# Layer 1 attention values in 32-column tiles of the TensorE array, leaky ReLU as one activation, and a rebuilt instruction order

### What does this kernel compute?

```python
def _L0(x, adj, weight, w_ih, w_hh, b_ih, b_hh):      # gated recurrence, three steps
    h = x
    for i in range(3):
        m = einsum('bnd,de->bne', h, weight[i])
        aggr = einsum('bst,bsd->btd', A, m)
        h = _gru_cell(aggr, h, w_ih, w_hh, b_ih, b_hh)
    return h

def _L1(x, G, proj_kernel, proj_bias, attn_fst, attn_snd):   # 8 heads of 32 features
    h = (x @ proj_kernel + proj_bias).reshape(b, n, 8, 32)
    lf = einsum('bnhc,hc->bnh', h, attn_fst)
    ls = einsum('bnhc,hc->bnh', h, attn_snd)
    logit = leaky_relu(lf[:, :, None, :] + ls[:, None, :, :], negative_slope=0.2)
    logit = where(G[..., None] == 1, logit, NEG_INF)
    attn = softmax(logit, axis=2)
    return einsum('bijh,bjhc->bihc', attn, h).reshape(b, n, 256)

def _L2(x, adj, W, a): ...      # one head, softmax over axis 1, elu at the end
def _L3(h, adj, W, a): ...      # one head, softmax over the last axis

x = layernorm(x + L0(x)); x = layernorm(x + L1(x)); x = layernorm(x + L2(x)); x = layernorm(x + L3(x))
```

### What does the change do?

- Layer 1's product of probabilities and values, A, becomes two contents. O takes the head's 32 value columns as the stationary operand and the transposed probabilities (128 columns) as the moving one, and writes 32 partitions and 128 columns; four heads lie above one another in a bank's partitions. VectorE copies the result to `below`, and A transposes it back with two transposes.
- The column of ones is gone. The softmax's sum comes from `accum_out` of the exponential on ScalarE, in each of 128 instructions that had none.
- Leaky ReLU was a scaled copy on ScalarE and a minimum on VectorE, with the sign turned; it is now one `Prelu` activation, in all three attention layers. PSUM is free after it, and VectorE only takes the maximum.
- The filling products use the bfloat16 identity (except the first lot), at another assumed length and share.
- The scheduler's durations and biases are new, so the order of all engines is another one.

```diff
--- before.py
+++ after.py
@@ -57,9 +57,9 @@
 
 
 
-    first = [("X", 0), ("X", 1), ("Y", 0), ("X", 2), ("Y", 1), ("A", 0), ("X", 3), ("Y", 2), ("Y", 3), ("A", 1)]
+    first = [("X", 0), ("X", 1), ("Y", 0), ("X", 2), ("Y", 1), ("O", 0), ("X", 3), ("A", 0), ("Y", 2), ("Y", 3), ("O", 1), ("A", 1)]
     if n == 1:
-        first = [("X", 0), ("X", 1), ("Y", 0), ("Y", 1), ("A", 0)]
+        first = [("X", 0), ("X", 1), ("Y", 0), ("Y", 1), ("O", 0), ("A", 0)]
     start = [("T", 0)] + [("P", g) for g in range(n)] + [("R", 0)]
     return ([(1, *c) for c in start + first] + [(2, *c) for c in start + [("X", 0), ("A", 0)]]
             + [(3, *c) for c in start + [("X", 0), ("Y", 0), ("A", 0)]])
@@ -103,12 +103,13 @@
 WAKE = {("act", "dve"): -38, ("act", "pe"): 28, ("act", "pool"): -20, ("dve", "act"): -62, ("dve", "pe"): 66, ("dve", "pool"): -35,
         ("pool", "act"): -115, ("pool", "dve"): -116, ("pool", "pe"): -60, ("sp", "pe"): 50}
 WINDOW = 50
-FILL = 0.7
+FILL = 0.9
+SMALL_PRODUCT = 56
 IDLE_PRODUCT = 213
 IDENT_READY = 1600
 
-LEAN = [[266837, 266837, 266837], [6451, 6451, 6451], [31895, 31895, 31895], [25523, 25523, 25523], [12278, 12278, 12278], [7484, 7484, 7484], [89381, 89381, 89381], [11169, 11169, 11169], [6555, 6555, 6555]]
-PAIR_LEAN = [0, 0, 0, 0, 0, 0, 0, 0]
+LEAN = [[0, 0, -1916], [-8558, -433, 0], [0, -125, 9694], [0, 0, -11476], [-980, 0, 79], [-1891, 3038, 0], [0, 0, 0], [0, 353, -2979], [-8566, 0, 0]]
+PAIR_LEAN = [0, 0, 22294, 0, 0, 0, -30423, -17457]
 LOADS = (["wT_0", "wih_0", "wih_1", "wih_2", "xT_0", "vectors", "whh_0", "whh_1", "whh_2", "x_0", "adj_0", "xT_1", "x_1", "adj_1", "wT_1", "wT_2", "bias1"]
          + [f"{m}_{p}" for p in (2, 3) for m in ("xT", "x", "adj")] + ["p1", "p1T", "p2", "p2T", "p3", "p3T"]
          + [f"{m}_{p}" for p in range(4, PAIRS) for m in ("xT", "x", "adj")])
@@ -286,12 +287,16 @@
                 deps += [of("dve", "negs", p), att("act", (layer, "R", 0))]
             if kind == "Y":
                 deps += [att("act", (layer, "X", u), 1)]
-            if kind == "A" and layer != 2:
-                deps += [att("act", (layer, "Y", 2 * u + 1 if layer == 1 else 0))]
+            if kind == "O":
+                deps += [att("act", (layer, "Y", 2 * u + 1))]
+            if kind == "A" and layer == 1:
+                deps += [att("dve", (layer, "O", u))]
+            if kind == "A" and layer == 3:
+                deps += [att("act", (layer, "Y", 0))]
             if kind == "A" and layer == 2:
                 deps += [att("dve", (2, "X", 0), 2)]
             spent = {"T": cost(0, 218), "P": 748 if layer == 1 else 718, "R": cost(20, 56), "X": 690 if layer == 1 else cost(20, 168),
-                     "Y": 436 if layer == 1 else cost(0, 109), "A": 1792 if layer == 1 else cost(0, 432)}[kind]
+                     "Y": 436 if layer == 1 else cost(0, 109), "O": 660, "A": 218 if layer == 1 else cost(0, 432)}[kind]
             task("pe", part, spent, *deps)
             drain[b] = me("dve")
             if kind == "T":
@@ -310,15 +315,17 @@
                 drain[b] = me("act")
             elif kind == "X" and layer == 1:
                 task("act", part, 478, me("pe"))
-                task("dve", part, 1330, me("act"))
-                drain[b] = of("dve", *part, lag=LAT - 730)
-                task("act", name(1), 1172, me("dve"))
+                task("dve", part, 600, me("act"))
+                drain[b] = me("act")
+                task("act", name(1), 1172 + 4 * 93, me("dve"))
             elif kind == "X":
                 task("act", part, cost(50, 107), me("pe"))
-                task("dve", part, cost(260, 270), me("act"))
-                drain[b] = of("dve", *part, lag=LAT - 60 - n * 200)
+                task("dve", part, cost(70, 135), me("act"))
+                drain[b] = me("act")
                 task("act", name(1), cost(0, 386), me("dve"))
                 task("dve", name(2), cost(200, 200) if layer == 2 else 80, me("act", 1))
+            elif kind == "O":
+                task("dve", part, 400, me("pe"))
             elif kind == "Y":
                 task("act", part, 478 if layer == 1 else cost(50, 107), me("pe"))
                 drain[b] = me("act")
@@ -352,7 +359,7 @@
     out, end, k = [], 0, 0
     for part in orders["pe"]:
         start = done["pe", part] - T["pe", part][0]
-        n = int(FILL * (start - end) / IDLE_PRODUCT)
+        n = int(FILL * (start - end) / (SMALL_PRODUCT if k else IDLE_PRODUCT))
         if not end:
 
             n = int((start - IDENT_READY) / (2 * IDLE_PRODUCT))
@@ -511,12 +518,13 @@
         xT_hi, xT_lo = (per_stream_late(n, lambda n: [P, KC, n * P], F32R) for n in ("xT_hi", "xT_lo"))
         b_wide = probT[1][:, 0:KC, :]
         below, result = (per_stream_late(n, lambda n: [P, n, D]) for n in ("below", "result"))
-        h1 = per_stream("h1", lambda n: [P, n, H, C + 1])
+        h1 = per_stream("h1", lambda n: [P, n, D])
         h2 = per_stream("h2", lambda n: [P, n, L2C])
         terms, rest = (per_stream(n, lambda n: [P, n, 2 * H]) for n in ("terms", "rest"))
         parts, rows = (per_stream(name, lambda n: [P, n, P], BF16) for name in ("parts", "rows"))
         mtop = [[sb(f"mtop_{s}_{i}", [P, HU]) for i in range(2)] for s in range(NSTR)]
         zsum = per_stream("zsum", lambda n: [P, n])
+        zsum1 = per_stream("zsum1", lambda n: [P, n, H])
         rz = [sb(f"rz_{s}", [P, H]) for s in range(NSTR)]
 
 
...
@@ -675,9 +683,6 @@
             for s in range(NSTR):
                 settle(pool.memset(parts[s][:], 0.0))
 
-            for s in range(NSTR):
-                pool.memset(h1[s][:], 1.0).then_inc(ones_ready, 1)
-
             def split_x(p):
 
                 r, b = p % NR, p % NH
@@ -810,10 +815,12 @@
                     kind, last = NODE[k - 1]
 
                     pe.wait_ge(u_ready if kind == "agg" else turn_drained, last + 1)
+                    pe.wait_ge(consts_done, 1)
                 else:
                     pe.wait_ge(ident_ready, 1)
+                eye = ident_b if k else ident
                 for _ in range(n):
-                    pe.matmul(node_bank[:, 0:P], ident[:], ident[:], start=True, stop=True)
+                    pe.matmul(node_bank[:, 0:P], eye[:], eye[:], start=True, stop=True)
 
             def aggregate(g):
 
@@ -897,7 +904,6 @@
                     pe.wait_ge(panel_drained, len(PANELS))
                     pe.wait_ge(p_split, len(widths))
                     pe.wait_ge(consts_done, 1)
-                    pe.wait_ge(ones_ready, NSTR)
                 elif bank not in att_bank:
 
                     c = (gates_rz + gates_ih).index(bank) % KC
@@ -969,12 +975,19 @@
                     for k in range(HU if layer == 1 else n):
                         last = pe.transpose(bank[:, k * P:(k + 1) * P], prob[s][u % 2 if layer == 1 else 0][:, k, :], ident[:])
                     return last
-                if layer == 1:
+                if kind == "O":
 
                     for half in range(2):
                         pe.wait_ge(*drained(q, at(q, 1, "Y", 2 * u + half)))
                     for h in range(H):
-                        last = pe.matmul(bank[:, h * (C + 1):(h + 1) * (C + 1)], probT[s][:, h, :], h1[s][:, u, h, :], start=True, stop=True)
+                        c, row = divmod(h * C, P)
+                        last = pe.matmul(bank[row:row + C, c * P:(c + 1) * P], h1[s][:, u, h * C:(h + 1) * C], probT[s][:, h, :], start=True, stop=True)
+                    return last
+                if layer == 1:
+
+                    pe.wait_ge(*drained(q, at(q, 1, "O", u)))
+                    for c in range(KC):
+                        last = pe.transpose(bank[:, c * P:(c + 1) * P], below[s][:, u, c * P:(c + 1) * P], ident[:])
                     return last
                 if layer == 2:
 
@@ -1053,20 +1066,20 @@
                 if kind == "X" and phase == 0:
 
                     w = HU if layer == 1 else n
-                    i = u if layer == 1 else 2 * n + layer - 2
                     e = flat(prob[s][u % 2][:, 0:w, :])
-                    act.activation(e, bank[:, 0:w * P], ACT.Copy, scale=-SLOPE).then_inc(scaled_ready[s], 1)
+                    act.activation(e, bank[:, 0:w * P], ACT.Prelu, alpha=SLOPE).then_inc(drained(q, j)[0], 1)
                 if kind == "X" and phase == 1 and layer == 1:
                     act.wait_ge(mtop_ready[s], nth(q, u, graphs=2, each=2))
                     for h in range(HU):
                         e = prob[s][u % 2][:, h, :]
-                        last = act.activation(e, e, ACT.Exp, scale=-1.0, bias=mtop[s][u % 2][:, h:h + 1])
+                        last = act.activation(e, e, ACT.Exp, bias=mtop[s][u % 2][:, h:h + 1],
+                                              accum_out=zsum1[s][:, u // 2, HU * (u % 2) + h:HU * (u % 2) + h + 1])
                     last.then_inc(prob_ready[s], 1)
                 if kind == "X" and phase == 1 and layer > 1:
```

(27 more changed lines are left out.)

### Where does the old version spend its time?

The page is one execution under the profiler, slowest core; times in us unless marked ns, Lnnn a source line. Parts: engine busy times, 40 slices in busy tenths (PEclk is TensorE's granted clock), DMA queues, the critical chain, the costliest instruction groups (busy, mean ns, idle before and its releaser), DMA issues.

```text
span 434.8 us, 9150 instructions; the slowest of 8 cores (430.3 to 434.8 us)
## 1 busy us (share of the span) xinstructions
PE 420.3 (97%) x3412; PEld 397.4 (91%) x3412; DVE 281.0 (65%) x698; ACT 260.2 (60%) x664; POOL 183.0 (42%) x430
## 2 busy tenths in 40 slices
PE   7999999999999999999999999999999989999993
PEld 6999999999899999989999999999999979888783
DVE  4685343577665747667766557665448797578973
ACT  2455454336957565647776566455445996696772
POOL 4053323254133555633432644465333206235664
PEclk9999999999999999999999999999999998899997
DMA  7940000210000000210000000000000000000002
GB/s 214 230 175 2 2 0 2 62 60 2 2 2 0 2 2 0 86 57 8 26 1 2 2 2 2 0 26 2 26 1 2 2 0 2 2 2 0 3 24 74
DMA packets 7243, 12.00 MB, mean 28 GB/s; under 512 B 928, under 2 KB 2336, under 8 KB 7200
## 3 DMA queue, kind: packets, MB, share of 16 engines
q1 hardware_dynamic: 7200, 11.42, 8.7%
HBM read 9.32 MB, written 2.10 MB: 26 GB/s over the span
## 4 chain that ended last, share of the span: by engine, by line
PE 78%; ACT 7%; DVE 6%; POOL 4%; issue 2%; DMA 2%; SPq 0%; POOLq 0%; DVEq 0%; ACTq 0%
PE gates_rz L765 10%; PE gates_rz L767 9%; PE gates_rz L766 9%; PE gates_ih L765 5%; PE gates_ih L767 5%; PE gates_ih L766 5%; PE node_bank L834 4%; PE att_bank L783 4%; PE att_bank L977 4%; PE att_bank L988 2%; PE att_bank L765 2%; PE node_bank L886 2%; PE att_bank L970 2%; PE att_bank L767 2%; PE att_bank L766 2%; PE att_bank L917 2%
## 5 line engine op out<-in xcount | busy, mean ns | idle before, releaser
L695 POOL TENSOR_TENSOR dd<-h_feat,nn 128x256 f32<-128x256 f32 x48 | 36.0, 749 | 96.0 <-ACT nn L1035 94.3
L765 PE MATMUL gates_rz<-h_hi,whh_hi 128*128 128x256 f32 x192 | 57.1, 298 | 0.2 <-DVE whh_lo L1141 0.2
L765 PE MATMUL gates_rz<-u_hi,wc_hi 128*128 128x256 f32 x192 | 56.7, 295 | 0.4 <-DVE u_lo L1189 0.4
L767 PE MATMUL gates_rz<-u_hi,wc_lo 128*128 128x256 f32 x192 | 53.9, 281 | 0.0
L767 PE MATMUL gates_rz<-h_hi,whh_lo 128*128 128x256 f32 x192 | 53.9, 281 | 0.0
L766 PE MATMUL gates_rz<-u_lo,wc_hi 128*128 128x256 f32 x192 | 53.8, 280 | 0.0
L766 PE MATMUL gates_rz<-h_lo,whh_hi 128*128 128x256 f32 x192 | 53.8, 280 | 0.0
L1194 DVE SCALAR_TENSOR_TENSOR pre<-tr,hn 128x256 f32<-128x256 f32 x48 | 22.2, 463 | 48.0 <-ACT hn L1025 47.8
L1024 ACT ACTIVATE tr<-gates_rz,half_b 128x256 f32<-128x256 f32 x48 | 22.7, 472 | 48.7 <-PE gates_ih L767 47.8
L1063 ACT ACTIVATE prob<-prob,mtop 128x128 f32<-128x128 f32 x128 | 40.6, 396 | 12.9 <-DVE mtop L1264 12.7
L765 PEld LDWEIGHTS gates_rz<-u_hi,wc_hi 128*128 128x128 f32 x192 | 36.3, 189 | 0.7 <-DVE u_lo L1189 0.6
(11 more groups left out here) (234 smaller groups left out, 1317.3 us busy)
## 6 DMA issues: line engine op xcount, KB each, us to landing
h_feat<-in_xT SPq DMA_DIRECT2D x8, 256.0 KB, 4.4
x_in<-in_x SPq DMA_DIRECT2D x8, 256.0 KB, 5.6
out<-result SPq DMA_DIRECT2D x7, 256.0 KB, 2.0
adj_in<-in_adj SPq DMA_DIRECT2D x8, 128.0 KB, 5.8
prob<-in_p SPq DMA_DIRECT2D x3, 256.0 KB, 8.6
y<-in_wT SPq DMA_DIRECT2D x2, 256.0 KB, 5.9
xn<-in_wih SPq DMA_DIRECT2D x2, 256.0 KB, 4.7
y<-in_whh SPq DMA_DIRECT2D x2, 256.0 KB, 7.5
```

The lines of the kernel that those rows point to most:

```text
L695: pool.tensor_tensor(dd[c][:], h_feat[r][:, c, :], nn[c][:], ALU.subtract).then_inc(d_ready[c], 1)
L765: pe.matmul(o, w_hi, x_hi, start=start, stop=False, skip_group_check=True)
L767: return pe.matmul(o, w_lo, x_hi, start=False, stop=stop, skip_group_check=True)
```

### How long did it take before?

| | us |
|---|---|
| median of 3 runs | 436.93 (436.19 to 437.0) |
| the profiled execution | 436.59 |
| span of its slowest core | 434.8 |
| TensorE busy in it | 420.3 (97%) |
| VectorE busy | 281.0 (65%) |
| ScalarE busy | 260.2 (60%) |
| GpSimd busy | 183.0 (42%) |

### Did it help?

New time over old: 0.9827, so faster.

| | before | after |
|---|---|---|
| median | 436.87 us (436.19 to 437.0, 4 runs) | 428.99 us (428.23 to 429.85, 4 runs) |
| ratio, 95% interval | | 0.9827 [0.9813, 0.9841] |
| span of the slowest core | 434.8 us | 426.6 us |

The kernel is 7.9 us faster. The first fence is from the page after: TensorE's and ScalarE's busy time, and the groups of the exponential and of leaky ReLU (busy us, mean ns, then idle time before).

A forecast was written before the change was run, and what follows sets the result against it. The prediction took TensorE to set the time up to about 360 us. From 436.9 us it took 9 for layer 1's values, 3 for VectorE and 1 for order, and added 3 for ScalarE: near 427, 8 chances in 10 between 418 and 435.

The forecast's parts named there:

- four terms: The forecast's sum from 436.9 us: 9 off for A, 3 off for VectorE, 3 back for ScalarE, 1 off for order.
- The four head products run beside one another: Layer 1's values on TensorE: eight products take 0.7 us, transposes add 0.43; a graph falls from 1.71 to about 1.15 us.
- tiles that do not overlap: Opposite case in layer 1's values: A stays 1.71 us, transposes add 0.43 per graph; about 444 us with ScalarE's reads; slower 0.07.
- What is saved while TensorE is full comes off the end: TensorE up to about 360 us: 16 graphs' shorter values take about 9 us off the time, nearly all where it is full.
- The new order is worth 1 us: In the tail: the new instruction order may pack the work somewhat better, say 1 us off.
- ScalarE's 128 reads give back 3 us: Layer 1's exponentials: 128 accumulator reads at 0.19 us, partly hidden, lengthen each by perhaps 0.15 us and add about 3 us.
- The minimum on VectorE is worth 3 us, behind 360 us only: VectorE loses 24.9 us of minima, gains 16 copies of about 0.4; matters behind 360 us only, 3 us less.

### Why the forecast held in time and missed in its parts

The forecast was 427 us; 428.99 us was measured, 7.9 us less than before where 9.9 was forecast. The main cause of the outcome is that the new code does less work per graph, and that the order of all engines was fitted to it anew; the first isn't enough alone, and the new biases alone do harm. The new code with the old scheduler biases took 436.24 us against 436.32 for the kernel before: no gain. The old code with the new biases took 447.12 us. Without any biases the new code took 436.0 us and the old one 452.47. That the sum of the forecast came within 2 us is luck in part: each of its four terms was mis-sized, and the largest was taken off at a place where little came off.

**The four head products run beside one another: right, and larger than forecast.** The forecast took 0.7 us for eight products and 0.43 for two transposes, in place of 1.71 us. They take 0.57 and 0.22 us, so a graph saves 0.92 us and a core 14.7 us of TensorE, where 9 was put down. The row that sized the transposes, two in 0.43 us at 369.65 us, was taken while the core ran at half clock (0.54 granted from 365 to 370 us, 0.77 from 370 to 375); at the full clock two take 0.22 us. A clock column beside the row would have told it. That the tiles' overlap is the cause was shown by putting all heads into one column tile: the sixteen records then took 1.86 us and the kernel 446.91 us. The forecast had priced tiles that do not overlap at about 444. The Trainium skill, "TensorE: Matmul & The Clock Gate", section "Why this matters for your kernels", gives 2.38 times for three such tiles with 512 columns. This case has 1.86 / 0.57 = 3.3 times for four tiles with 128 columns, which agrees: both are 0.8 of the number of tiles.

**What is saved while TensorE is full comes off the end: the step that failed.** The forecast took 9 us off directly, as if the recurrence would end that much earlier. The transpose that ends it starts at 354.2 us after 355.2 on the slowest cores, 1.0 us earlier (2.0 in the mean of the cores), and the last gate products, which it waits for, start no earlier (344.0 us in both in the mean). TensorE used the free time for more attention work, the values of 11 graphs in place of 8 up to 345 us, and the gain came out behind the recurrence, where 72.4 us are left instead of 79.6 (5.7 us less in the mean of the cores). Whether it comes out at all is a matter of order. With the new code under the old biases the last gate products were issued by 339.6 us, 5.3 us earlier than in the kernel before, but the last state update took until 363.6 us. One activation of it, whose operand was ready at 342.1 us, stood in ScalarE's program order behind attention work and started at 357.1; ScalarE was busy for 22.45 of the 24 us. The saving on TensorE had become a queue on ScalarE.

**The new order is worth 1 us: wrong.** On the new code the new biases are worth 7.3 us (436.24 to 428.99), nearly the whole of the measured gain. What the new durations do to the order apart from them wasn't measured.

**ScalarE's 128 reads give back 3 us: wrong.** They are 24.3 us of rows but make four exponentials only some 0.4 us longer (1.65 us after 1.17 to 1.28), and without them the kernel's ratio to the kernel before was 0.982 [0.9799, 0.984] against 0.9827: nothing that can be measured. The fitted order has room for them. Nor are they what filled ScalarE under the old biases: 24 of them stand in the 15 us for which the last activation waits there, about 2.4 us at 0.1 us each (an estimate from the rows; it was not run).

**The minimum on VectorE is worth 3 us, behind 360 us only: too narrow.** With the two-step leaky ReLU put back in the new order the kernel took 453.45 us, 24.5 more, TensorE waited 11.8 us for the minimum, on transposes and logits of the attention, and the recurrence ended 15.7 us later. The step matters where TensorE is full as well: in the kernel before, three minima of 0.68 us stood on VectorE ahead of the last state update, between 349.8 and 353.1 us. How much it is worth with an order made for it stays open, and so does the split of the gain between it and the column tiles.

**Fillers and clock.** The forecast counted nothing for them. For the fillers that held: the old ones in the new kernel gave 0.9814 [0.9792, 0.9836], and the new ones in the old kernel raised the mean clock from 0.990 to 0.992 only and left the time at 436.78 us. For the clock it held less well. The mean of the eight cores rose from 0.991 to 0.996 with the change (to 0.995 with the old fillers). In the kernel before a core at 0.996 took 430.7 us and one at 0.985 434.6, so some 2 of the 7.9 us come with the clock (an estimate from these two cores). Why the new kernel keeps its clock was not settled.

So the time was near, but its sum was not right term by term: TensorE's saving was larger than put down, the give-back on ScalarE was too small to be seen, the minimum was worth more than its place in the tail, and the part of all this that reached the end was set by the order.

### What carries over to other kernels?

Where several engines run fixed orders made from a cost table, price a change together with its order. Here the same code was worth 0.1, 18.1 or 16.5 us under three sets of biases, and removed work moved to a queue on another engine until the order was fitted again. Look for the event that gates the last work (here the transpose that ends the recurrence) and split the time there: when it comes, and what follows it. Narrow products with 128 stationary rows and 32 columns pay as four column tiles side by side, as long as the transposes back cost less than is saved: here 1.71 us became 0.57 and 0.22.

### What did the runs show of the hardware that was not expected?

A float32 product's record with a stationary operand of only 32 columns takes 0.116 us when its neighbours share its column tile, no less than the 0.107 us of one with 128 columns; only the overlap of tiles shortened it, to 0.036 us. And in the kernel before core 5 ran at half clock, the lower of the two levels, for some 7 us (0.50 in every microsecond from 366 to 372) with TensorE busy all the time: it had been at 1.00 through the slices from 345 to 365 us, busy for 4.42 to 4.89 of each 5 us. Cores 0, 3, 6 and 7 had slices of 0.66 to 0.87 between 350 and 370 us; cores 1, 2 and 4, with the same program, had none. With other fillers six of the eight cores stayed at 1.00 from 345 to 400 us in the profiled execution, but the kernel was no faster: in the 11 executions a core with a clock of 0.996 or more took 432.2 us in the mean, where without these fillers it took 430.1 (17 and 3 records), so the fillers cost about what the clock gave back. What makes them cost it was not settled.
